# The order of four skewed streams within a round, in a layer of two attentions

## The edit

Within a round the streams are now sorted the other way: c3 first and c0 last. The stages, the skew, the work of each stage and its waits stay; the sequence in which PSUM banks are handed out follows the new `ORDER`.

```diff
-    ORDER = [(name, a, c) for _, c, name, a in
-             sorted((n + SKEW * c, c, name, a) for n, (name, a) in enumerate(STAGES) for c in range(NCH))]
+    ORDER = [(name, a, -behind) for _, behind, name, a in
+             sorted((n + SKEW * c, -c, name, a) for n, (name, a) in enumerate(STAGES) for c in range(NCH))]
```

## What the kernel has to compute

```python
def self_attn(x, Wq, Wk, Wv):
    Q, K, V = (x @ Wq, x @ Wk, x @ Wv)
    energy = jnp.einsum('bqd,bkd->bqk', Q, K)
    lengths = jnp.sum(energy[:, 0] != 0, axis=-1)
    pad = kidx[None, None, :] >= lengths[:, None, None]
    causal = (kidx[None, :] > kidx[:, None])[None]
    energy = jnp.where(pad | causal, NEG_INF, energy)
    score = jax.nn.softmax(energy / np.sqrt(DK), axis=-1)
    return jnp.einsum('bqk,bkd->bqd', score, V)
...
z = self_attn(x, Wq1, Wk1, Wv1)
x = layer_norm(x + z, ln1_g, ln1_b)
z = cross_attn(x, context, Wq2, Wk2, Wv2)   # the same with K, V of context, no causal mask
x = layer_norm(x + z, ln2_g, ln2_b)
z = jax.nn.relu(x @ fc1_w + fc1_b)
z = z @ fc2_w + fc2_b
return layer_norm(x + z, ln3_g, ln3_b)
```

## Where the time went without the edit

| what | value |
|---|---|
| time, median of 3 runs | 1135.13 us (1132.43 to 1139.12) |
| profiled execution, its own time | 1128.47 us |
| its span | 1126.7 us |
| granted TensorE clock, mean | 0.952 |
| TensorE busy in the span | 954.4 us (85%) |
| VectorE busy | 755.2 us (67%) |
| ScalarE busy | 581.4 us (52%) |
| GpSimd busy | 419.7 us (37%) |

### Profiler output for the unedited kernel

One profiled execution on the slowest core, in us unless ns is written; L12 is line 12 of the kernel. 1 busy time (PEld: TensorE's weight loads), 2 busy tenths in 40 slices (PEclk: granted clock), 3 DMA queues, 4 the chain that ended last, 5 costly groups with the idle time before them and its releaser, 6 DMA issues. The chain is left out here.

```text
span 1126.7 us, 27897 instructions
## 1 busy us (share of the span) xinstructions
PE 954.4 (85%) x11407; PEld 663.6 (59%) x11407; DVE 755.2 (67%) x2039; ACT 581.4 (52%) x960; POOL 419.7 (37%) x438
## 2 busy tenths in 40 slices
PE   8998899999999988988898785776658586689997
PEld 6677445444544456777677483445446465557776
DVE  5886877557565555654575134688999999546764
ACT  4655565555555545634563551575554654335442
POOL 5310300000000024657002656356787978533341
PEclk9999999999999999999999897998878898799999
DMA  7000000000000025000000322000000000000001
GB/s 282 2 2 3 20 1 1 1 0 1 1 1 0 1 117 195 2 3 3 2 3 6 101 81 100 1 1 1 2 2 3 2 3 2 2 1 2 3 2 39
DMA packets 16301, 28.01 MB, mean 25 GB/s; under 512 B 1200, under 2 KB 13616, under 8 KB 15664
## 3 DMA queue, kind: packets, MB, share of 16 engines
q1 hardware_dynamic: 14864, 23.61, 5.9%
q0 software_dynamic: 1024, 2.10, 0.6%
q10 hardware_dynamic: 288, 0.52, 0.2%
HBM read 20.33 MB, written 5.90 MB: 23 GB/s over the span
## 5 line engine op out<-in xcount | busy, mean ns | idle before, releaser
L1490 PE MATMUL l0f_ctl<-l1f_in,l0f_in 128*128 128x512 f32 x320 | 143.9, 592 | 0.0
L134 POOL TENSOR_SCALAR row_var_eps<-row_mean_var 128x4 f32<-128x4 f32 (+1 forms) x20 | 4.5, 225 | 355.8 <-DVE row_mean_var L129 355.0
L669 DVE TENSOR_REDUCE l_neg_max<-l_ring 128x4 f32<-128x512 f32 x128 | 82.0, 682 | 43.4 <-PE l_ring L476 43.1
L609 ACT ACTIVATE l_probs<-l_scores 128x1024 f32<-128x1024 f32 x64 | 65.5, 1023 | 79.8 <-PE l_scores L484 79.8
L2938 ACT COPY l2f_blocks_sb<-l2f_right_t_sb 32x1024 f32<-32x1024 f32 x64 | 66.8, 1044 | 67.6 <-PE l2f_given_ps L2863 34.9
L1490 PEld LDWEIGHTS l0f_ctl<-l1f_in,l0f_in 128*128 128x128 f32 x320 | 60.9, 190 | 68.4 <-issue 66.3
L2863 PE MATMUL l2f_given_ps<-l2f_blocks_sb,l2f_left_t_sb 128*32 128x128 f32 x1024 | 47.7, 363 | 32.0 <-ACT l1f_in L2944 20.4
L833 POOL TENSOR_TENSOR l_squares<-l_exps 128x1024 f32<-128x1024 f32 x32 | 61.8, 1932 | 33.8 <-ACT l_exps L1103 33.8
L1196 DVE TENSOR_REDUCE l_neg_max<-l_scores 128x8 f32<-128x1024 f32 x32 | 39.2, 1225 | 43.2 <-PE l_scores L885 43.2
L2863 PEld LDWEIGHTS l2f_given_ps<-l2f_blocks_sb,l2f_left_t_sb 128*32 128x32 f32 x1024 | 41.9, 148 | 44.1 <-issue 43.9
L430 POOL TENSOR_SCALAR_AFFINE_SELECT l_probs<-l_probs 128x1024 f32<-128x1024 f32 x32 | 34.9, 1092 | 61.6 <-ACT l_probs L609 61.6
(11 more groups left out here) (499 smaller groups left out, 2703.3 us busy)
## 6 DMA issues: line engine op xcount, KB each, us to landing
l1f_in<-in_l1f SPq DMA_DIRECT2D x1, 4580.0 KB, 14.6
l0f_in<-in_l0f SPq DMA_DIRECT2D x1, 2304.0 KB, 8.4
l0f_in<-in_l2f SPq DMA_DIRECT2D x1, 2080.5 KB, 20.2
l1f_in<-in_l2u SPq DMA_DIRECT2D x1, 2048.0 KB, 9.3
sorted_rows<-first_in SPq DMA_DIRECT2D x1, 1856.0 KB, 11.5
l1f_sorted<-sorted_rows SPq DMA_DIRECT2D x7, 256.0 KB, 4.6
expert_rows<-l1f_sorted SPq DMA_DIRECT2D x7, 256.0 KB, 2.2
l_in<-in_l SPq DMA_DIRECT2D x1, 962.5 KB, 12.5
```

What stands on the lines that cost most here:

```text
L609: nc.scalar.activation(probs[c % 2][:, 2 * pair:2 * pair + 2], scores2[:, :, :, :, :], ACT.Exp, scale=SCORE_SCALE).then_inc(exp_done, 1)
L669: ring.free(V.tensor_reduce(out, score_bank(b, half, g), AX.X, ALU.max, negate=True), ("score", b, half, g))
L1490: return nc.tensor.matmul(out, lhs, rhs, start=start, stop=stop)
```

## Timing with the edit

Slower: a run takes 0.79% more time than it did.

The time rises from 1135.48 to 1140.20 us (medians of 20 runs each, 1126.73 to 1143.11 and 1137.64 to 1152.53). The ratio is 1.0079 with a 95% interval of 1.0056 to 1.0101: slower, by about 9 us if the ratio is taken of 1135.48, while the two medians lie 4.7 us apart. The profiled execution after took 1138.08 us, 9.6 more than the one before.

What follows compares the result with a forecast made beforehand. It took no engine to be full in the layer, time passing in waits made by each engine's fixed program order; 2.4 + 5.6 + 4.0 - 4.5 - 2.4 = +5.1 us gave about 1140 us, range 1131 to 1147.

Steps and rivals of the forecast that it cites:

- Between the attentions: Between the two attentions, c3's q product to the first exponential: 5.7 us in place of 1.7, a loss of +4.0.
- The start: At the layer's start c3's rows come late, behind c1's scores (1.35 us) and c2's values (1.05) on TensorE: +2.4 us.
- the 1.35 us for c1's scores behind c3's projections: Part of the start's +2.4 us: c1's scores product, formerly behind c3's projections' place, was counted as extra on TensorE.
- Statistics behind the weighing: In each attention c0's statistics follow c1's weighing and begin at 727.88 instead of 725.08: +2.8 us, twice, +5.6.
- Closer exponentials: In both attentions ScalarE no longer waits 0.75 us per transpose, another stream's exponential lying between: three times each, -4.5 us.
- The end: At the layer's end VectorE skips a 1.23 us wait in c0's final addition and 1.15 before c2's statistics: -2.4 us.
- The sum: Over the layer, five terms give +5.1 us, so about 1140 us; terms overlap, nothing outside the layer should move.
- the three chances: Whole kernel's time: faster by over 0.5% 0.12, within 0.5% 0.43, slower by over 0.5% 0.45.

## Looking back

### Why the prediction was right on the direction and half of the size

The main cause, outright: with the youngest stream first in each round, every engine serves the stream that is furthest ahead (c0 of the four, c3 being the youngest) last, behind younger streams whose inputs are not there yet. No engine is full in this layer (VectorE, the busiest, works 74.9 of 98.8 us), so what stands in front of c0 and waits makes c0 late and the engines idle. In one trace of each kernel the layer grew from 98.8 to 110.6 us. Putting back the old order at the start, between the attentions and at the end, and VectorE's statistics ahead of the weighing, took the ratio of times from 1.0079 (1.0056 to 1.0101) to 1.0022 (0.9993 to 1.0051) and the layer to 105.0 us.

The forecast had +5.1 us in five terms. The trace has +11.8, and the difference is nearly all at the layer's end.

- **Between the attentions, forecast +4.0 us: right.** c1's scores stand behind c3's q product, and c0's mask and maximum behind c1's and c2's scores and lengths. From the start of c3's q product to c0's second exponential it took 5.1 us in place of 1.7 (+3.4), and from c3's power (the step in which GpSimd turns the variance of c3's rows into a scale) 11.2 in place of 6.9 (+4.3). With the old order in these rounds alone the latter was 8.3 us, and with the new order at a granted clock of 0.99 it was 11.3, so here the order sets the time and not the clock.
- **The start, forecast +2.4: the size was right by luck.** c0's first exponential came 2.6 us later within the layer, but 1.7 us of this is TensorE's clock, mostly at its lower level (0.62 in place of 1.00) during c3's projections and c2's values: these took 3.08 and 1.68 us in place of 1.98 and 1.05. The step that was mis-sized is the 1.35 us for c1's scores behind c3's projections: c2's scores, which stood ahead of c3's value product before, moved behind it, so only c2's values are extra there. With the old order in the first five rounds and the same granted clock (0.83 on average in both) c0's first exponential came after 33.5 us, against 34.0 with the new one. In all four kernels with the new order in these rounds the clock was 0.82 to 0.85, in the four with the old one 0.83 to 0.95, so the order may have a part in the clock; this was not separated.
- **Statistics behind the weighing, forecast +5.6: right mechanism, too large.** Taking the statistics first on VectorE returned 3.6 us, 1.8 in each attention where the forecast had 2.8. The forecast counted the whole time to the end of c1's weighing; in the old order a maximum of c3 stood in that place too.
- **Closer exponentials, forecast -4.5: not shown as a gain of its own.** ScalarE's waits of 0.75 us did vanish, and c0's to c3's exponentials moved from 8.2 to 5.6 us and from 9.5 to 5.5. But c3's power followed its exponential after 13.5 and 13.8 us in place of 9.7 and 10.1. From c0's exponential to c3's power the two attentions together took 0.9 us longer than before, close to the +5.6 - 4.5 = +1.1 of the forecast; with the 3.6 us of the statistics taken off, 2.7 are gained there. Both terms were about 2 us too large, and their errors cancel, which is luck. Nor is this gain shown to be one of closer exponentials: c0's come late in that kernel, and part of it may be the others catching up with them. With the order of the exponentials alone put into the old kernel, on TensorE and ScalarE, they were 1.5 us closer in each attention and the layer 1.0 us longer, the time unchanged (ratio 1.0019, 0.9984 to 1.0054). The Trainium skill, page Perfetto Trace Analysis, section Optimization Strategy, advises to look for the gaps of the most contended engine and to make what they wait for start sooner. In this layer ScalarE is not that engine: it works 56.6 us of the 98.8, and VectorE 74.9.
- **The end, forecast -2.4: this step failed, with the sign.** From c3's second power to the next layer it took 27.0 us in place of 22.9, +4.0; with the old order in the last rounds alone 25.1. The forecast looked at the final addition alone, which indeed no longer stands ahead of the statistics of c2. It missed two steps of c0 that the order makes late. c0's narrow product waits on TensorE behind younger streams: its result is taken up at 773.4 us in place of 763.2, 10.2 later, where c3's power is 7.9 later. And VectorE takes c1's narrow product, for which it waits 3.60 us, ahead of c0's statistics, which begin at 778.4 in place of 763.9: the same kind of loss that the forecast had counted in each attention, and not here. GpSimd, too, has three streams' residuals ahead of c0's power there, until 779.7, where before it had one; which of these binds was not tested one by one. VectorE then has the four final additions close together at the end, and c2's, for which TensorE's last 24 transposes of the layer wait, is done 11.5 us later than before.
- **The sum, forecast +5.1 and 1140 us.** The median is 1140.2 us, and that it falls on the forecast is luck: the ratio of 1.0079 is about 9 us, and the trace has 11.8 in the layer. By pieces the forecast had +2.4 at the start, +1.1 inside the two attentions, +4.0 between them and -2.4 at the end; the trace has +2.6, +0.9, +4.3 and +4.0. So the end alone is 6.4 of the 6.7 us that are missing. The largest of the three chances, 0.45, was given to slower by over 0.5%.

Open: of the 11.8 us some 6 were still there with all four places undone. 2.1 of them lie ahead of c0's first exponential and 2.9 between the attentions, both at a lower clock (0.83 in place of 0.95, 0.73 in place of 1.00), 2.7 lie at the end, and 1.5 are gained inside the attentions. At the end c0's narrow product is late there too, by some 2.7 us, and one more residual on GpSimd holds the feed-forward part's first power back by about 1.2 us at most. How much of the clock's share the order itself causes was not separated, and neither was the sequence of the PSUM banks, which moved together with the order in every kernel but the one that swaps VectorE's steps alone.

### What to carry to other kernels

In a software pipeline of a few streams whose engines each walk through a fixed program, none of them full, try the stream that is furthest ahead first in each round: here its steps had the oldest inputs, and what stood ahead of it made it wait. Do not price shorter gaps on one engine before the path to the end is followed; put the landmarks of the streams side by side, and price each change by how far it moves them. A loss that is found in one phase is to be looked for in every phase: here the statistics that stand behind another stream's step were priced in both attentions and not in the feed-forward part, and the end of the layer is where the forecast fell short. Where an order must be mixed, look at each engine and phase by itself: undoing one swap on VectorE returned 3.6 us, and the order of the exponentials alone, put into the old kernel, gained nothing.

### What was not expected of the hardware

The same products under the same order ran at either level of TensorE's clock, and the start of the layer was up to 2 us longer where the lower level was granted. Four projections of c3, before, at a granted clock of 1.00:

```profile
712.27 1.98 PE L2501 MATMUL l_work<-xnT,l_in 128*128 128x512 f32 x4 [0.68 <-ACT xnT L2596]
```

In the kernel with the old order put back at four places, where these rounds have the same order, the granted clock over them was 0.56:

```profile
712.56 3.52 PE L2501 MATMUL l_work<-xnT,l_in 128*128 128x512 f32 x4 [0.68 <-ACT xnT L2596]
```

In both, TensorE had waited 0.68 us for normalised rows just before. Four kernels with the same order in these rounds reached c0's first exponential after 31.4 and 31.5 us at a mean granted clock of 0.95, after 32.5 at 0.89 and after 33.5 at 0.83. The Trainium skill, page TensorE: Matmul & The Clock Gate, section What's actually happening, names two levels, 1.2 GHz for an array that has been idle and 2.4 GHz for a busy one. The trace agrees on the levels, as 3.52 us at mostly the lower one are 1.8 times 1.98. So two microseconds in a layer like this one should be compared over several traces, or at an equal clock, before they are put down to an edit.
